# Attention over a context: the copy of the high keys to the other rows, in four pieces over four steps

**Profiler page.** How to read it: one execution, slowest core, us unless ns; L and a number is a source line. 1 busy time by engine, 2 the same in 40 slices (tenths; PEclk the granted TensorE clock), 3 DMA queues, 4 the chain that set the end, 5 groups by cost and what they waited for, 6 DMA issues and landing times. The chain is left out here.

```text
span 2685.6 us, 50876 instructions
## 1 busy us (share of the span) xinstructions
PE 2306.9 (86%) x16041; PEld 1237.0 (46%) x16041; DVE 2087.0 (78%) x3863; ACT 1395.4 (52%) x2743; POOL 1505.5 (56%) x1059
## 2 busy tenths in 40 slices
PE   7999599999999999999996786499999688688654
PEld 4444123222233232322223555499998466566443
DVE  6888677887777877777775995788887887577677
ACT  2111265555555555555552443488887565344365
POOL 1766477777777777777763442377776763000022
PEclk9999699999999999999997885699999699788887
DMA  5000000000000000000000001577886210000000
GB/s 187 1 0 0 24 25 24 19 19 22 24 24 24 24 24 24 24 24 24 18 6 0 1 0 36 214 270 266 265 262 186 64 49 22 1 0 0 1 8 24
DMA packets 57401, 149.76 MB, mean 56 GB/s; under 512 B 15024, under 2 KB 31216, under 8 KB 51056
## 3 DMA queue, kind: packets, MB, share of 16 engines
q0 software_dynamic: 14352, 88.49, 10.1%
q1 hardware_dynamic: 42976, 60.39, 7.6%
HBM read 119.67 MB, written 16.52 MB: 51 GB/s over the span
## 5 line engine op out<-in xcount | busy, mean ns | idle before, releaser
L944 ACT ACTIVATE xa0a_probs<-xa0a_score 128x512 f32<-128x512 f32 (+1 forms) x832 | 456.0, 597 | 412.4 <-PE xa0a_score L1037 411.6
L791 DVE TENSOR_REDUCE xa0a_part_max<-xa0a_wide 128x1 f32<-128x400 f32 (+1 forms) x1024 | 516.8, 565 | 160.0 <-PE xa0a_wide L1015 160.0
L742 POOL TENSOR_TENSOR xa0a_pool_added<-xa0a_pool_added,xa0a_probs 128x1024 f32<-128x1024 f32 x224 | 553.9, 2473 | 45.8 <-ACT xa0a_probs L944 31.8
L1048 PE MATMUL xa0a_value<-xa0a_probs,xa0a_values 128*64 128x512 f32 (+1 forms) x1664 | 443.1, 617 | 0.0
L1035 PE MATMUL xa0a_score<-xa0a_q_twice,xa0a_k_parts 128*128 128x512 f16 (+1 forms) x832 | 321.3, 386 | 10.7 <-ACT xa0a_probs L944 9.5
L1037 PE MATMUL xa0a_score<-xa0a_q_shift,xa0a_k_ones 128*128 128x512 f16 (+1 forms) x832 | 316.3, 380 | 0.0
L1035 PEld LDWEIGHTS xa0a_score<-xa0a_q_twice,xa0a_k_parts 128*128 128x128 f16 (+1 forms) x832 | 81.4, 98 | 357.6 <-ACT xa0a_probs L944 296.8
L742 POOL TENSOR_TENSOR xa0a_pool_added<-xa0a_probs 128x1024 f32<-128x1024 f32 x32 | 75.3, 2353 | 266.3 <-ACT xa0a_probs L944 266.3
L1867 PE MATMUL moep_made<-moep_x_t,moep_in_hi 128*128 128x256 f16 x1316 | 199.5, 275 | 4.4 <-issue 2.8
L1730 POOL TENSOR_TENSOR moep_hidden_lo<-moep_hidden,moep_hidden_hi 128x256 f16<-128x256 f32 x141 | 139.2, 1000 | 60.6 <-ACT moep_hidden_hi L1762 59.9
L1015 PE MATMUL xa0a_wide<-xa0a_k_parts,xa0a_q_twice 64*128 64x401 f16 (+1 forms) x512 | 142.6, 342 | 18.5 <-DVE xa0a_part_max L791 12.9
(11 more groups left out here) (349 smaller groups left out, 5189.9 us busy)
## 6 DMA issues: line engine op xcount, KB each, us to landing
xa_kv<-in_ctx SPq DMA_DIRECT2D x32, 384.0 KB
lowered_rows<-moep_result SPq DMA_DIRECT2D x47, 256.0 KB, 3.1
xa0a_q_twice<-xa_queries SPq DMA_DIRECT2D x64, 128.0 KB, 2.3
xa0f_tall<-in_fold_tall SPq DMA_DIRECT2D x16, 384.0 KB, 3.0
xa0a_q_shift<-xa_queries SPq DMA_DIRECT2D x32, 128.0 KB, 2.2
keep_x<-in_x SPq DMA_DIRECT2D x4, 512.0 KB, 6.7
token_rows<-moer_rows SPq DMA_DIRECT2D x16, 128.0 KB, 1.7
keep_w_gating<-in_w_gating SPq DMA_DIRECT2D x1, 2048.0 KB, 15.1
```

The costliest lines, as they stand in the source:

```text
L742: nc.gpsimd.tensor_tensor(pool_added[:], so_far[:], probs[(c + j) % SLOTS][:], ALU.add).then_inc(pool_adds, 1)
L791: nc.vector.tensor_reduce(part_max[:, i // 4, i % 4:i % 4 + 1], wide[(FILLS + i) % RING][:, 0:n], AX_X, ALU.max).then_inc(wide_read, 1)
L944: nc.scalar.activation(probs[slot][0:rows, half * HALF_Q:(half + 1) * HALF_Q], score[half][0:rows, :], ACT.Exp).then_inc(probs_ready, 1)
L1048: last = nc.tensor.matmul(value[half * D_C:(half + 1) * D_C, :], values[j][0:n, c, :], probs[(c + j) % SLOTS][0:n, half * HALF_Q:(half + 1 ...
```

**Old kernel.**

| what | value |
|---|---|
| time, median of 3 | 2686.83 us (2681.96 to 2696.82) |
| profiled execution, its time | 2687.37 us |
| its span | 2685.6 us |
| PE busy | 2306.9 us (86%) |
| DVE busy | 2087.0 us (78%) |
| POOL busy | 1505.5 us (56%) |
| ACT busy | 1395.4 us (52%) |
| copy of the high keys (line 917) | 32 times, median 1528 ns, from 309.0 to 1363.5 us |
| granted PE clock, 350 to 650 us | 1.00 |
| PE busy in each 50 us from 350 to 650 us | 48.08 to 48.76 us |

**Reference program.**

```python
kv_r = _apply_rope(kv_c, sin_k[None], cos_k[None])
q_r = jnp.einsum('bshq,hqr->bhsr', q_big, W_qr)
k_r = jnp.einsum('bld,hdr->bhlr', kv_r, W_kr)
scores = jnp.einsum('bhsr,bhlr->bhsl', q_r, k_r)
attn = jax.nn.softmax(scores, axis=-1)
ctx_c = jnp.einsum('bhsl,bld->bhsd', attn, kv_r)
```

**Change tried.** One constant gives the place of the copy, one function does it, and two waits on TensorE go by its count. A piece covers the columns between two neighbours of `CUTS` (0, 401, 801, 1201, 1601). Pieces 1 and 3 are those that the maxima read from `k_ones`; pieces 0 and 2 are read only by the scores of the entry itself. Before, the whole copy stood behind the exponentials of step 1; after, pieces 1 and 3 stand behind those of step 2, piece 0 behind those of step 3 and piece 2 behind those of step 5.

```diff
-    ONES_STEP, COPY_STEP = 1, 4
+    ONES_AT, COPY_STEP = {2: (1, 3), 3: (0,), 5: (2,)}, 4
+    ONES = len(CUTS) - 1
...
-            def copy_keys(t, j):
+            def copy_keys(t, j, part):
 
                 b = t * PAIR + j
+                cols = slice(CUTS[part], CUTS[part + 1])
                 act.wait_ge(keys_hi, b * FILLS + FILLS)
-                nc.scalar.copy(k_ones[j][D_C:P, :], k_parts[j][0:D_C, :]).then_inc(ones_ready, 1)
+                nc.scalar.copy(k_ones[j][D_C:P, cols], k_parts[j][0:D_C, cols]).then_inc(ones_ready, 1)
...
-                        if c == ONES_STEP:
-                            copy_keys(*following)
+                        for part in ONES_AT.get(c, ()):
+                            copy_keys(*following, part)
...
-            copy_keys(0, 0)
+            for part in (1, 3, 0, 2):
+                copy_keys(0, 0, part)
...
             def max_scores(t, j, i):
                 b = t * PAIR + j
                 if i == 0:
-                    pe.wait_ge(ones_ready, b + 1)
+                    pe.wait_ge(ones_ready, b * ONES + 1)
                     pe.wait_ge(q_in[j], t * (3 * DMA) + 3 * DMA)
+                if i == 2:
+                    pe.wait_ge(ones_ready, b * ONES + 2)
...
                 if c == 0:
+                    pe.wait_ge(ones_ready, b * ONES + ONES)
                     pe.wait_ge(q_in[j], t * (3 * DMA) + 3 * DMA)
```

**Estimate beforehand.** TensorE was taken to set the pace of the context attention, with ScalarE's copy its one exception per entry. 31 copies times 0.35 us, 10.9 us, plus one or two more gave 2675 us, range 2669 to 2682.

**After the run.** Run time stayed within half a per cent, down by 0.27%.

The changed kernel takes 2682.14 us (median of 22 runs, 2674.82 to 2685.89) against 2687.47 us of the kernel before, taken in turn with it (22 runs, 2681.96 to 2696.82). The ratio is 0.9973, with a 95% interval from 0.9964 to 0.9982, which is 5 to 10 us gained. The profiled execution of the changed kernel has a span of 2680.8 us.

The account below looks back on a forecast made before the run.

Parts of the forecast that it names:

- Where the copy cost: ScalarE's 1.53 us key copy delays the exponentials of step 2; TensorE loses 0.35 us per entry before step 3's scores.
- That the pieces fit into ScalarE's gaps: Pieces of about 0.45 us: two end near 714.3, before the maxima at 714.65; the others fill ScalarE's waits for TensorE.
- That everything behind moves forward with TensorE: After the copy's old place TensorE runs on; reductions and the chain to the next entry's maxima move forward with it.
- That the copy is TensorE's one exception in an entry: In context attention TensorE sets the pace with 0.1 us gaps, others waiting every step; only the copy stops it, once per entry.
- The sum: Over the context attention: 31 copies times 0.35 us, 10.9 us, plus one or two for waiting scores and first entry.
- The way to the other side: Pieces well over 1 us delay the exponentials of steps 3 and 5: two 0.35 us waits for one, about 2698 us.

**Why the direction was right and the size was not.**

The forecast was 2675 us, 11.8 us faster, with a range of 2669 to 2682; measured were 2682.14 us, just past the upper end of that range, and a ratio of 0.9973 (0.9964 to 0.9982), by which 5 to 10 us were gained. The batch entries alternate between a long kind, in which TensorE also projects the finished pair, and a short kind without that. **The main cause of the outcome: the copy's new place saves TensorE 0.41 us in every entry, but in the short ones the vector engine's addition of two chunks of exponentials takes 2.50 us in place of 2.08, since it comes 0.40 us earlier and still has to wait for the same GpSimd instruction to end. Those entries stay at 32.77 us; only the long ones fall, from 36.00 to 35.59 us.** With the two GpSimd additions that stand in the way cut to 8 columns in both kernels, both kinds of entry fall by 0.41 us, and the kernels are 12.3 us apart (2678.27 and 2665.98 us).

- *Where the copy cost.* The forecast said that the copy of 1.53 us, ahead of the exponentials of step 2, makes TensorE wait about 0.35 us before the scores of step 3 of every entry. This held: the wait, 7.8 us from 400 to 1300 us, is gone, and the scores follow the values after 1.01 us in place of 1.36. The gain per entry is 0.41 us, a little more, because the second half of the scores had waited too.
- *That the pieces fit into ScalarE's gaps.* A piece was put at 0.45 us and takes 0.53 (0.95 for two in a row). That did no harm: the two pieces for the maxima end 0.24 us before these start, and with all pieces cut to 8 columns (0.20 us each) the entries stayed at 35.59 and 32.76 us. The new place alone was not enough: with the whole copy put behind the exponentials of step 2, undivided, the kernel took 2687.93 us, as much as before, since the first maxima then waited for the copy, 9.6 us from 400 to 1300 us. A divided copy at the old place was not tried.
- *That everything behind moves forward with TensorE.* This is the step that failed. The forecast had TensorE run on and the reductions and the chain to the next entry's maxima move forward by the same 0.35 us. In the short entries the reductions did not: the vector engine, with an addition and eight reductions in a row from 729.99 to 736.35 us, could not end its addition any earlier, and the maxima waited 0.62 us for the reductions in place of 0.39. In the long entries the addition is stretched to the same 2.5 us, but the vector engine waits there for TensorE's projection right after, 3.24 us before the change and 2.84 us after it, and so nothing is lost.
- *That the copy is TensorE's one exception in an entry.* The forecast took the vector engine to wait for TensorE in every step. The trace before the change had TensorE waiting for the vector engine too, from 400 to 1300 us: 5.1 us for the reductions (13 times, so in every second entry) and 13.9 us for the maxima of the rows (26 times). The first of these waits stands right behind the vector addition, and it grew to 8.2 us.
- *The sum.* The term of 31 entries times 0.35 us, 10.9 us, is 15 entries times 0.41 us, 6.15 us. From the first copy of the value sums to the last the trace shows 6.06 us. One or two microseconds had been added for the second half of the scores, which is within the 0.41 us, and for the first entry's shorter way to its maxima, which brings 0.93 us (57.01 and 56.08 us from the second split of the first pair's keys on ScalarE to the first copy of the value sums). Together that is 7.0 us, within the 5 to 10 us measured.
- *The way to the other side*, pieces so long that two later exponentials come late, did not occur: pieces of 0.53 us are far from the microsecond that it needed.

The trace before the change held a sign of this. The vector addition took 2.08 us where the two later ones in the same entry, with GpSimd idle, take 2.47 us for both, and TensorE's maxima already waited 0.39 us behind it. That the 0.85 us more were a wait for GpSimd, whose timetable TensorE does not move here, was shown by cutting one side or the other to 8 columns: without the long GpSimd additions the vector addition takes 1.22 us in both kernels, and with GpSimd's additions left whole a vector addition of 8 columns still takes 1.45 us.

The Trainium skill, "SBUF — State Buffer", section "SBUF: two separate sides", says that the vector engine and GpSimd share one pair of ports to the memory as an exclusive lock: the one that starts first has it for its whole instruction and the other is blocked, also where the vector operation has two inputs in SBUF and the GpSimd operation reads SBUF. The traces agree, at the places where the two meet: the vector addition of 8 columns lasted up to the end of GpSimd's instruction, within 0.01 us, and one of 1024 columns took 1.22 us when no long GpSimd instruction was running.

**What to carry to other kernels.**

A gain at one engine is worth only what the next wait in the chain lets through: go on from the place of the change to every instruction that will start earlier, and ask what its end hangs on. An instruction that takes longer in one place than elsewhere (2.08 against 1.22 us) can be a wait in disguise; if another engine's timetable ends it, starting earlier makes it longer and not sooner done. Where entries alternate, time each kind by itself: a mean gain of 0.2 us per entry was 0.41 and nothing.

**What was not expected of the hardware.**

With the changed kernel's vector addition cut to 128 x 8, both inputs in SBUF (the on-chip memory that holds the exponentials), it still took 1.45 us, as long as the GpSimd addition that ran beside it had left (1.44 us). The other direction is seen as well: of GpSimd's four additions in a row the second took 3.21 us in the changed kernel, and 2.36 us, like the others, when the vector addition had only 8 columns. So GpSimd was held up in turn, by 0.85 us, while the vector engine added. The vector engine's 1024 reductions in the kernel before, whose one input lies in PSUM (the memory in which TensorE puts its products), took 555 to 576 ns each, whether GpSimd was adding beside them or not. The Trainium skill, "SBUF — State Buffer", section "Who interferes with whom", says that issue order decides which of the two engines blocks; in every trace here with both additions whole, GpSimd's first addition had started before the vector addition, and the vector engine waited.
